# Attention layer of a graph network: the closing block is dissolved into the last groups of the edge loop

### Which function is being tuned?

```python
# h = relu(layernorm(x)), then layer 1 on h:
q = (src @ Wq.T + bq).reshape(-1, 8, 16)         # src = h[rows], tgt = h[cols]
k = (tgt @ Wk.T + bk).reshape(-1, 8, 16)
v = (tgt @ Wv.T + bv).reshape(-1, 8, 16)
exp_att = exp(clip(einsum('ehd,ehd->eh', q, k) / 4, -10, 10))
att_sum = segment_sum(exp_att, rows)
out = segment_sum((exp_att / (att_sum[rows] + 1e-8))[..., None] * v, rows)
out = out + h                                     # the node's own row
out = (out - mean(out)) * rsqrt(var(out) + 1e-6) * gamma + beta
x = x + out
```

### What was edited?

The block behind the loop is gone. Its steps stand within the loop's own instruction streams: step k's bins can get no later tile than `complete[k]`, a bound that holds for every input, and at group `end_at[k]` (the group with that tile, four groups late) DVE takes the reciprocal and the mean. They fall at groups 525, 527, 528, 529, 531, 532, 533, 535, 536, 537, 539, 540 and 540. PE then adds the own rows: two f32 matmuls with the identity, over 512 columns each, into one bank; ACT copies the result back to `acc`, DVE takes the statistics one group later, and ACT takes roots for lots of three or two steps. POOL and SP do their part of the steps behind the last gather and the last load. To have a bank for this, the queries and the sums of the groups from 519 (`FEW`) on use two banks each in place of three, and PE takes `sums` before `queries` there. Results stay in `acc`; the tile `o1` is gone. Waits of the gathers move to semaphores of layer 0, counted on.

```diff
+        FEW = -(-(N_EDGES // P) // G) - 2
+        assert FEW % 3 == 0
+        queries_at = lambda u: 1 + (u % 3 if u < FEW else (u - FEW) % 2)
+        totals_at = lambda u: (0, 4, 5)[u % 3] if u < FEW else (0, 4)[(u - FEW) % 2]
+        one_before = lambda u: u - 3 if u < FEW + 2 else u - 2
+        total = lambda u: bank[totals_at(u)]
+
+        complete = [(N_EDGES + min((k + 1) * NT, BINS) * (P - 1)) // P for k in range(NODE_STEPS)]
+        end_at = [(complete[k] - 1) // G + LAG1 for k in range(NODE_STEPS)]
+        lots2 = [(0, 3), (3, 6), (6, 9), (9, 11), (11, 13)]
...
+                for k in range(NODE_STEPS):
+                    g.wait_ge(s_z, k + 1)
+                    g.tensor_tensor(out=acc[:, cut(k), 0:D], in0=acc[:, cut(k), 0:D],
+                                    in1=gam[:, :].unsqueeze(1).to_broadcast([P, nt(k), D]), op=ALU.mult)\
+                     .then_inc(s_fin, 1)
+                    g.wait_ge(s_fin, 2 * k + 1)
+                    g.tensor_tensor(out=acc[:, cut(k), 0:D], in0=acc[:, cut(k), 0:D], in1=xs[:, cut(k), :],
+                                    op=ALU.add).then_inc(s_fin, 1)
...
+                def inverse_sums(k):
+                    v.wait_ge(s_a1, complete[k])
+                    c.inc(v.reciprocal(out=rw(k), in_=acc[:, cut(k), D:W]))
+
+                def mean(k):
+                    after(v, c)
+                    averaged[k] = c.inc(v.tensor_tensor(
+                        out=by_head(acc[:, cut(k), 0:D]), in0=by_head(acc[:, cut(k), 0:D]),
+                        in1=rw(k).unsqueeze(3).to_broadcast([P, nt(k), HEADS, HEAD_DIM]), op=ALU.mult))
+
+                def statistics(k):
+                    v.wait_ge(s_kept, k + 1)
+                    for n in range(k * NT, k * NT + nt(k)):
+                        c.inc(v.bn_stats(out=stats[:, n, :], in_=acc[:, n, 0:D]))
+                    after(v, c)
+                    for n in range(k * NT, k * NT + nt(k)):
+                        ins = v.bn_aggr(out=mv[:, n, :], in_=stats[:, n, :])
+                    ins.then_inc(s_var2, 1)
+
+                def scale(j):
+                    v.wait_ge(s_root2, j + 1)
+                    c.inc(v.reciprocal(out=inverse(j), in_=deviation(j)))
+                    c.inc(v.reciprocal(out=rstd[:, in_lot(j)], in_=deviation(j)))
+                    after(v, c)
+                    v.scalar_tensor_tensor(out=nbias[:, in_lot(j)], in0=mv[:, in_lot(j), 0], scalar=-1.0,
+                                           in1=inverse(j), op0=ALU.mult, op1=ALU.mult).then_inc(s_ln2, 1)
+
+                def end_pieces(u):
+                    for j, (k0, k1) in enumerate(lots2):
+                        if end_at[k1 - 1] + 2 == u:
+                            scale(j)
+                    for k in range(NODE_STEPS):
+                        if end_at[k] + 1 == u:
+                            statistics(k)
+                    for k in range(NODE_STEPS):
+                        if end_at[k] == u:
+                            inverse_sums(k)
+                            mean(k)
...
+                for u in range(GROUPS + LAG1 + 2):
                     if u < GROUPS:
                         product(u)
-                    if u >= LAG1:
+                    if LAG1 <= u < GROUPS + LAG1:
                         add(u - LAG1, 0)
                     if u < GROUPS:
                         reduced = reduce(u)
-                    if u >= LAG1:
+                    if LAG1 <= u < GROUPS + LAG1:
                         add(u - LAG1, 1)
                     if u < GROUPS:
                         clip(u, reduced)
-                    if u >= LAG1:
+                    if LAG1 <= u < GROUPS + LAG1:
                         add(u - LAG1, 2)
                     if 1 <= u <= GROUPS:
                         weigh(u - 1)
                     if u + 5 < GROUPS:
                         hot(u + 5)
-                v.wait_ge(s_a1, GROUPS * G)
+                    end_pieces(u)
...
+                def keep_sum(k):
+                    a.wait_ge(s_own, k + 1)
+                    a.activation(acc[:, cut(k), 0:D], with_own(k), ACT.Copy).then_inc(s_kept, 1)
+
+                def root(j):
+                    if j:
+                        a.wait_ge(s_ln2, j)
+                    else:
+                        a.wait_ge(s_a1, FEW * G)
+                    a.wait_ge(s_var2, lots2[j][1])
+                    a.activation(deviation(j), mv[:, in_lot(j), 1], ACT.Sqrt, bias=eps[:, 0:1]).then_inc(s_root2, 1)
+
+                def normal(j, k):
+                    a.wait_ge(s_ln2, j + 1)
+                    for n in range(k * NT, k * NT + nt(k)):
+                        ins = a.activation(acc[:, n, 0:D], acc[:, n, 0:D], ACT.Identity, scale=rstd[:, n:n + 1],
+                                           bias=nbias[:, n:n + 1])
+                    ins.then_inc(s_z, 1)
+
+                roots = {j: end_at[k1 - 1] + 1 for j, (k0, k1) in enumerate(lots2)}
+                normals = {k: (j, roots[j] + 2 + k - k0) for j, (k0, k1) in enumerate(lots2) for k in range(k0, k1)}
+
+                for u in range(GROUPS + LAG1 + 5):
                     if u + 4 < GROUPS:
                         distance(u + 4)
                         own_lane(u + 4)
-                    expo(u)
+                    if u < GROUPS:
+                        expo(u)
+                    for k in range(NODE_STEPS):
+                        if end_at[k] + 1 == u:
+                            keep_sum(k)
+                    for j in range(len(lots2)):
+                        if roots[j] == u:
+                            root(j)
+                    for k, (j, when) in normals.items():
+                        if when == u:
+                            normal(j, k)
+                assert max(when for j, when in normals.values()) < GROUPS + LAG1 + 5
...
-                        t.wait_ge(s_prod, u - 2)
+                        t.wait_ge(s_prod, one_before(u) + 1)
                     for i in range(G):
-                        ins = t.matmul(bank[1 + u % 3][:, i * D:(i + 1) * D], ohT[:, u % 4, i * P:(i + 1) * P], rows[i],
+                        ins = t.matmul(bank[queries_at(u)][:, i * D:(i + 1) * D], ohT[:, u % 4, i * P:(i + 1) * P], rows[i],
                                        start=True, stop=True)
                     ins.then_inc(s_q, 1)
...
-                        t.wait_ge(s_a1, (u - 2) * G)
+                        t.wait_ge(s_a1, (one_before(u) + 1) * G)
...
+                def add_own(k):
+                    after(t, c, averaged[k])
+                    if k:
+                        t.wait_ge(s_kept, k)
+                    else:
+                        t.wait_ge(s_prod, FEW)
+                    o = bank[3][:, 0:nt(k) * D]
+                    t.matmul(o, ident[:, :], acc[:, cut(k), 0:D], start=True, stop=False)
+                    t.matmul(o, ident[:, :], hs[:, cut(k), :].rearrange("p n f -> p (n f)"), start=False, stop=True)\
+                     .then_inc(s_own, 1)
+
+                for u in range(GROUPS + LAG1):
+                    if u + 3 < FEW:
                         queries(u + 3)
-                    if u >= 2:
+                    if 2 <= u < GROUPS + 2:
                         sums(u - 2)
-
+                    if FEW <= u + 3 < GROUPS:
+                        queries(u + 3)
+                    for k in range(NODE_STEPS):
+                        if end_at[k] == u:
+                            add_own(k)
...
-    layer1.close()
-
-    with ExitStack() as phase:
-        o1 = sbp(phase, "o1", [P, BINS, D], FP32)
...
```

More of the change, by code:

```diff
@@ L1563, in build @@
         s_i1 = sem("s_i1")
-        s_gk = [sem(f"s_gk{i}") for i in range(RING1)]
+        before_1 = [16 * sum(lot_size[i::GSEMS]) for i in range(RING1)]
         s_o1 = sem("s_o1")
@@ L1573, in build @@
         s_a1 = sem("s_a1")
-        total = lambda u: bank[(0, 4, 5)[u % 3]]
+        FEW = -(-(N_EDGES // P) // G) - 2
[6 more added lines that the diff above has]
+        end_at = [(complete[k] - 1) // G + LAG1 for k in range(NODE_STEPS)]
+        assert end_at[0] - LAG1 > FEW + 1 and complete[-1] == TILES
+        lots2 = [(0, 3), (3, 6), (6, 9), (9, 11), (11, 13)]
+        assert lots2[-1][1] == NODE_STEPS
+        in_lot = lambda j: slice(lots2[j][0] * NT, min(lots2[j][1] * NT, BINS))
+        eps = sbp(phase, "eps2", [P, 1], FP32)
+        rw = lambda k: bank[7][:, P + k % 2 * NT * HEADS:P + (k % 2 * NT + nt(k)) * HEADS]\
+            .rearrange("p (n h) -> p n h", h=HEADS)
+        with_own = lambda k: bank[3][:, 0:nt(k) * D].rearrange("p (n f) -> p n f", f=D)
+        deviation = lambda j: bank[5][:, in_lot(j)]
+        inverse = lambda j: bank[5][:, P + in_lot(j).start:P + in_lot(j).stop]
+        s_own = sem("s_own2")
+        c = Count(sem("s_v5"))
+        averaged = {}
+        s_kept = sem("s_kept2")
+        s_ln2 = sem("s_ln2")
+        s_z = sem("s_z")
+        s_var2 = sem("s_var2")
+        s_root2 = sem("s_root2")
+        s_fin = sem("s_fin")
```

(31 more changed lines are left out.)

### What does the profiler show before the change?

How to read it: one execution, slowest core, us unless ns; L and a number is a source line. 1 busy time by engine, 2 the same in 40 slices (tenths; PEclk the granted TensorE clock), 3 DMA queues, 4 the chain that set the end, 5 groups by cost and what they waited for, 6 DMA issues and landing times. The chain is left out here.

```text
span 4282.1 us, 71816 instructions
## 1 busy us (share of the span) xinstructions
PE 2406.5 (56%) x17659; PEld 2043.1 (48%) x17659; DVE 3014.2 (70%) x8511; ACT 1907.8 (45%) x5540; POOL 3146.2 (73%) x3337
## 2 busy tenths in 40 slices
PE   7655655655665665554365555555555555555552
PEld 4444543544554554453345555555454544554442
DVE  8767766766766866764367777777777777777777
ACT  5354654554465365356363333333333333333334
POOL 3677777777777777777657777777777777777776
PEclk9666666766666666665578877777878788778886
DMA  4343433343343344334354444444444444444442
GB/s 127 95 108 82 107 108 90 100 109 97 92 109 104 84 109 110 82 107 107 76 165 132 133 132 132 131 133 132 131 133 131 132 132 132 133 132 132 132 133 87
DMA packets 258615, 495.79 MB, mean 116 GB/s; under 512 B 73683, under 2 KB 168395, under 8 KB 258220
## 3 DMA queue, kind: packets, MB, share of 16 engines
q0 software_dynamic: 153968, 371.50, 31.4%
q1 hardware_dynamic: 102544, 117.41, 9.7%
q10 hardware_dynamic: 1708, 2.30, 0.2%
HBM read 471.43 MB, written 59.32 MB: 124 GB/s over the span
## 5 line engine op out<-in xcount | busy, mean ns | idle before, releaser
L1595 POOL DMA_INDIRECT kv<-kv_table,dst_i x1611 | 1523.1, 945 | 500.0 <-issue 490.4
L549 POOL DMA_INDIRECT got<-hk_table,dst x1563 | 1509.3, 966 | 494.8 <-issue 461.8
L1733 PE MATMUL bank<-qs,ohT 128*128 x3222 | 629.0, 345 | 887.3 <-DVE prod L1615 843.3
L1077 PE MATMUL bank<-got,oh 128*128 x2187 | 593.8, 281 | 774.5 <-DVE acc L815 257.6
L815 DVE TENSOR_TENSOR acc<-acc,bank 128x129 f32 x2187 | 634.4, 290 | 531.4 <-PE bank L1079 195.8
L1733 PEld LDWEIGHTS bank<-qs,ohT 128*128 128x128 f32 x3222 | 525.9, 243 | 992.5 <-issue 697.4
L1077 PEld LDWEIGHTS bank<-got,oh 128*128 128x128 bf16 x2187 | 279.1, 128 | 900.0 <-issue 634.3
L1181 ACT ACTIVATE away<-iota,negx 128x128 bf16<-128x128 f32 x2187 | 707.7, 386 | 0.0
L1701 ACT ACTIVATE wv_s<-att 128x24 f32<-128x24 f32 x537 | 119.6, 223 | 1263.2 <-DVE wv_s L1636 1219.8
L1743 PE MATMUL bank<-wv_s,oh_f 128*128 128x136 f32 x3222 | 607.8, 339 | 6.9 <-DVE wv_s L1636 6.9
L1078 PE MATMUL bank<-got,oh 128*128 x2187 | 605.6, 286 | 0.0
(11 more groups left out here) (241 smaller groups left out, 2952.0 us busy)
## 6 DMA issues: line engine op xcount, KB each, us to landing
lane_r<-lane_of_slot SPq DMA_DIRECT2D x269, 192.0 KB, 3.3
slots_by_bin<-sorted_chunk SPq DMA_DIRECT2D x637, 61.0 KB
kv<-kv_table,dst_i POOLq DMA_INDIRECT x1611, 3.1
got<-hk_table,dst POOLq DMA_INDIRECT x1563
kv_table<-new_kv SPq DMA_DIRECT2D x12, 512.0 KB, 2.9
hk_table<-hk POOLq DMA_DIRECT2D x6, 772.0 KB, 5.6
own_part<-oh SPq DMA_DIRECT2D x24, 128.0 KB, 1.9
out<-o SPq DMA_DIRECT2D x12, 256.0 KB
```

The source lines that it names most:

```text
L549: g.indirect_dma_start(out=got[:, (tile0[k] + t) % RING0, :], out_offset=None, in_=hk_d, in_offset=bass.IndirectOffsetOnAxis(dst0[:, k % 2 ...
L1077: t.matmul(o, w, low, start=True, stop=False)
L1595: g.indirect_dma_start(out=kv[:, r, i, :], out_offset=None, in_=kv_d, in_offset=bass.IndirectOffsetOnAxis(dst_i[:, t:t + 1], 0))\
L1733: ins = t.matmul(bank[1 + u % 3][:, i * D:(i + 1) * D], ohT[:, u % 4, i * P:(i + 1) * P], rows[i], start=True, stop=True)
```

### What were the times without the change?

| what | value |
|---|---|
| time, median of 3 runs (lowest to highest) | 4295.68 us (4294.82 to 4297.03) |
| profiled execution: its own time, span of the trace | 4283.85 us, 4282.1 us |
| busy share of the span | POOL 73%, DVE 70%, PE 56%, ACT 45% |
| last `product` of the loop begins | 4225.61 us |
| end block: first DVE operation, last POOL operation on the chain | 4234.39 us, 4278.69 us |
| busy in 4200 to 4225 us (25 us) | PE 11.26, DVE 16.95, ACT 5.30, POOL 17.98 us; granted clock 0.90 |
| busy in 4250 to 4282.1 us (32.1 us) | PE 0, DVE 22.07, ACT 19.58, POOL 26.16 us; granted clock 0.50 |
| each of POOL's two operations of an end step (128x512) | 1.27 us |

### What was predicted before the run?

Near the end POOL's gathers bind, with about 1 us of DVE slack per group. DVE reaching group 537 near 4247 us, then 20 to 27 and 17 us, gave a span of 4284 to 4291; predicted time 4301 us, range 4286 to 4314.

### Faster or slower?

Change in run time: +0.37%.

| | kernel before | changed kernel |
|---|---|---|
| time, median of 6 runs each (lowest to highest) | 4295.70 us (4294.37 to 4297.03) | 4311.86 us (4306.36 to 4315.38) |
| ratio, 95% interval | | 1.0037 (1.0027 to 1.0047), slower |
| profiled execution: its own time, span | 4283.85, 4282.1 us | 4310.91, 4309.1 us |
| last gather starts, POOL's last operation ends | 4222.82, 4279.21 us | 4231.80, 4302.91 us |
| last gather's start to the end of the span | 59.3 us | 77.3 us |

The account below looks back on a forecast made before the run.

Parts of the forecast that it names:

- the sum: All terms of the forecast added up: the span ends at 4284 to 4291 us, against 4282.1 before.
- the 48 us of the block behind the loop: Block from 4234.39 us to the span's end: removed, its work put into DVE's stream from group 525, its time back as waits.
- eight waits of DVE for the sum with the own rows: In the loop, groups 525 to 536: about 1.4 us of wait in each of eight steps, 11 us.
- the addition on PE: In the loop: four passes of 512 columns at the fast pace, about 1.9 us; 3.7 us with queries, copy and signals.
- the slow pace: Behind the loop: PE at 0.27 us for a matmul, so an addition takes up to 3.6 us.
- to reach group 537: At the loop's end: DVE gets there near 4247 us, against some 4228 before.
- the chain of the last five steps: Behind the loop: five more statistics in a serial chain of mean, addition, copy and statistics, 20 to 27 us.
- five steps one behind another on POOL: Behind the last root, which stands ahead of step 8's normalization: steps 8 to 12 run serially, 17 us with the store.
- The strongest way to the other side: PE's additions are ready when DVE asks for the statistics: some 20 us of waits fall away, 4278 us; faster had 0.18.

### Why was the prediction right, and too small?

**What was forecast.** The forecast was 4301 us in a range from 4286 to 4314, some 5 us more than before, with the largest chance (0.44) on a change of under 0.2%. Measured were 16.2 us more, 0.37%. The mechanism was right, the price was two thirds too small: the sum ended 2 to 9 us later than the kernel before, where the traces have 18.0 us from the last gather on. That the time lies within the range is owed to a range 28 us wide as much as to the sum.

**Main cause.** The change made the kernel 0.37% slower (4311.86 us against 4295.70, ratio 1.0027 to 1.0047), because in each of the 13 end steps (the work of the removed block, four bins a step) DVE has to stand and wait for a round trip that it started itself: mean on DVE, addition of the own rows on PE, copy on ACT, statistics on DVE. The changed kernel's trace has 27.0 us of these waits, where the end takes 18.0 us longer from the last gather on. With the statistics one group later, so that other work fills the round trip, the waits fall to 1.0 us and the kernel takes 0.9989 (0.9980 to 0.9998) of the time before.

**The removed block.** The prediction said that the 48 us of the block behind the loop come back as waits and work in DVE's stream. That is what happened. POOL's gathers, which bind the loop, kept their pace (948 ns each against 946), and a kernel with only the fewer banks and PE's new order took the time of before (ratio 0.9999).

**The wait in the loop.** Forecast were eight waits of DVE for the sum with the own rows, 1.4 us each, 11 us; measured were 17.0 us. The mis-sized term is the addition on PE: 1.9 us was taken from matmuls at the fast pace. It does not follow from them (0.16 us for 136 columns gives 2.4 us for four passes of 512 in proportion), but it holds at a granted clock of 1.00. Of these eight additions, though, three ran at 0.50 (1.2 GHz) and took 3.6 to 3.7 us, and two more, at 0.61 and 0.67, 3.1 and 2.8 us. The forecast counted the slow pace only behind the loop. That the wait sets the time was tested by size: in the changed kernel it was 27.0 us in all, with a ratio of 1.0037; with PE's addition ahead of its queries it was 19.2 us and 1.0019, with the own rows' matmul also ahead of the mean 11.2 us and 1.0005.

**DVE's own work.** DVE was forecast to be through with the loop's last product and its work (to reach group 537) 24 us behind the last gather; it took 32.3 us, 8 more. Six are the waits; about 2.4 us are three clips of DVE that took 1.12, 0.72 and 1.09 us in place of 0.17, each beside a POOL operation. But extra work on DVE was not the main cause: with the own rows added by DVE itself, 13 more operations that took 11.9 us, and no round trip, the ratio was 1.0003.

**Behind the loop.** For the chain of the last five steps, from group 537 to the last root, 20 to 27 us were forecast and 25.6 measured (its slow additions took 3.8 us; the forecast had 3.6, where its own row, 0.27 us for 136 columns, gives 4.1 in proportion). For the rest, one normalization, five steps one behind another on POOL and the store, 17 us were forecast and 19.3 measured. The part on POOL's queue was right: with three normalizations ahead of the last root in ACT's order the end came 7.1 us earlier in the trace (ratio 1.0025, not clear of 1.0037 by itself). What the sum lacked is POOL's way out of the loop's block: the span ends 6.2 us after POOL's last operation, against 2.9 us where a block of its own follows the loop. That POOL's exit is the reason follows from two versions in which DVE took the last operations: with POOL done 11.5 us ahead of DVE the span ended 3.6 us after DVE, with POOL done 1.1 us ahead it ended 6.2 us after POOL. What the exit consists of is open.

**The strongest way to the other side** was named rightly: additions that are ready when DVE asks. The forecast gave it 4278 us, some 20 us below its own 4301. The step was sized well: with the statistics one group later the ratio fell from 1.0037 to 0.9989, which is again some 20 us. But the sum that it was taken from was 11 us too low, so that this kernel came out 5.0 us below the kernel before and not 18. Only with ACT's order at the end mended too, the own rows' matmul first and banks of their own for the last two steps did a version take 0.9968 (0.9956 to 0.9980) of the time before, 13.9 us less.

**Table loads** were left out of the sum, rightly: without the root, and so without five loads of 1.28 us, the changed kernel stayed at 1.0041.

### What carries over to other kernels?

In this kernel, work moved into a loop's slack paid only where no in-order engine waited for its result in the same turn: count the round trip over the other engines, with PE at its slow pace, and place the reader one turn behind it. That is needed but may not be enough: with the own rows added by DVE itself there was no such wait and still no gain (1.0003). The Trainium skill, "Perfetto Trace Analysis", section "Optimization Strategy", says that interleaving regimes with different limits may help; the trace agrees only with that distance kept, 0.9989 with it against 1.0037 without. And look at what stands ahead of the last operations in each engine's order: one root ahead of ready work cost 7 us of the changed kernel's trace.

### What did the runs show of the hardware?

A DVE operation beside a POOL operation can take several times as long. In the changed kernel's timeline:

```profile
4229.74 0.17 DVE L1671 TENSOR_SCALAR att<-att 128x24 f32<-128x24 f32 x1
...
4234.12 1.26 POOL L1640 TENSOR_TENSOR acc<-acc,xs 128x512 f32<-128x512 f32 x1
...
4234.30 1.12 DVE L1671 TENSOR_SCALAR att<-att 128x24 f32<-128x24 f32 x1
```

The clip takes 0.17 us in most turns (first row), and in the last row it ends with POOL's operation. With the own rows added by DVE, both inputs in SBUF, one addition took 1.54 us in place of 0.69, beside POOL (first row without, last row with it):

```profile
4219.07 0.69 DVE L1709 TENSOR_TENSOR acc<-acc,hs 128x512 f32<-128x512 f32 x1
...
4229.95 1.26 POOL L1640 TENSOR_TENSOR acc<-acc,xs 128x512 f32<-128x512 f32 x1
4230.22 1.54 DVE L1709 TENSOR_TENSOR acc<-acc,hs 128x512 f32<-128x512 f32 x1
```

The Trainium skill, "SBUF — State Buffer", section "Who interferes with whom", says that DVE and GpSimd (here POOL) share a pair of ports, that one of them holds it for a whole instruction, and that tensor_scalar and DVE operations with two inputs in SBUF can meet there. Both cases agree; products and per-head sums, with one input in SBUF, kept their 0.55 us beside POOL.

POOL's way out of the loop's block, in which it issued the gathers, showed as 6.15 to 6.24 us from its last operation to the end of the span in every version where POOL worked last and the program ended there, and as 6.56 and 6.59 us where a small block with SP's wait for the stores followed. In the kernel before it did not show: POOL's last gather ended 10 us ahead of DVE's work there.
